# Third stage of a two-layer kernel: row scaling and output norm on ScalarE, whole-bank adds on VectorE

## The diff under test

ScalarE now applies the output norm (`on = oc * rstd - mean * rstd`, the bias `o_nb` from VectorE) and multiplies the eight gathered tiles by the routing weights, in place. VectorE then multiplies `on` by the norm's weight row and adds `on` and the two weighted blocks to x, each over 128x512 at once. ScalarE's new steps stand between `part_of_qk(b, 0)` and `part_of_qk(b, 1)`, and between the copy into `gwT` and `part_of_qk(b, 2)`.

```diff
+                def o_apply(b):                                  # ScalarE
+                    act.wait_ge(C["onb_ok"], b + 1)
+                    for t in range(NT):
+                        nc.scalar.activation(on[:, t], oc[:, t], ACT.Identity, scale=nmo.rstd[:, t:t + 1],
+                                             bias=o_nb[:, t:t + 1]).then_inc(C["on_ok"], 1)
+
+                def f_weigh(b):
+                    act.wait_ge(got[b % 2], 16 * 2 * NT * (b // 2 + 1))
+                    for k in range(2):
+                        for t in range(NT):
+                            nc.scalar.activation(ffn[:, b % 2, k, t], ffn[:, b % 2, k, t], ACT.Copy,
+                                                 scale=w_two[:, b, k, t:t + 1]).then_inc(C["ffn_ok"], 1)
...
                     y_apply(1)
                     o_rsqrt(0)
+                    o_apply(0)
+                    f_weigh(0)
                     x_rsqrt(0)
...
                     part_of_qk(b, 0)
+                    if nxt is not None:
+                        o_apply(nxt)
                     part_of_qk(b, 1)
                     act.wait_ge(C["v_ps"], b + 1)
                     nc.scalar.copy(v_all[:, b * NT:(b + 1) * NT].rearrange("p t d -> p (t d)"), banks[7][:]).then_inc(C["v_ok"], 1)
                     act.wait_ge(C["gwT_ps"], b + 1)
                     nc.scalar.copy(gwT[0:E], banks[6][0:E, :]).then_inc(C["gwT_ok"], 1)
+                    if nxt is not None:
+                        f_weigh(nxt)
                     part_of_qk(b, 2)
...
                 def o_apply(b):                                  # VectorE
                     refined(nc, dve, own1, nmo, C["ro"], b + 1)
-                    for t in range(NT):
-                        i = own1.did(nc.vector.scalar_tensor_tensor(on[:, t], oc[:, t], nmo.mv[:, t, 0:1], no_rows[:, 0],
-                                                                    ALU.subtract, ALU.mult))
-                    own1.after(i)
+                    nc.vector.scalar_tensor_tensor(o_nb[:], nmo.mv[:, :, 0], -1.0, nmo.rstd[:], ALU.mult, ALU.mult).then_inc(C["onb_ok"], 1)
 
                 def x_stats(b):
 
-                    dve.wait_ge(got[b % 2], 16 * 2 * NT * (b // 2 + 1))
+                    rows = tiles_of(x1, b)
+                    dve.wait_ge(C["on_ok"], NT * b + NT)
+                    own1.now(nc.vector.tensor_tensor(on[:], on[:], no_rows[:, 0].unsqueeze(1).broadcast_to([P, NT, DM]), ALU.mult))
+                    own1.now(nc.vector.tensor_tensor(rows, on[:], rows, ALU.add))
                     for k in range(2):
-                        for t in range(NT):
-                            if k:
-                                own1.after(own1.n - NT + 1)
-                            i = own1.did(nc.vector.scalar_tensor_tensor(tile_of(x1, b, t), ffn[:, b % 2, k, t], w_two[:, b, k, t:t + 1],
-                                                                        tile_of(x1, b, t), ALU.mult, ALU.add))
-                    own1.after(i)
+                        dve.wait_ge(C["ffn_ok"], 2 * NT * b + NT * (k + 1))
+                        own1.now(nc.vector.tensor_tensor(rows, ffn[:, b % 2, k], rows, ALU.add))
                     assert own1.n == FFN_AT, own1.n
-                    for t in range(NT):
-                        i = own1.did(nc.vector.scalar_tensor_tensor(tile_of(x1, b, t), on[:, t], nmo.rstd[:, t:t + 1],
-                                                                    tile_of(x1, b, t), ALU.mult, ALU.add))
-                    own1.after(i)
                     norm_stats(nc, dve, own1, gap, nmx, lambda t: tile_of(x1, b, t), C["vx"])
```

More of the change, by code:

```diff
@@ L45 @@
 DVE_A1, DVE_A2 = 21, 53
-DVE_C1, DVE_C2 = 40, 46
+DVE_C1, DVE_C2 = 28, 46
 REGION = NB * S + P
-DVE_FIRST, COUNTS_AT, IDX_AT, FFN_AT = 13, 18, 33, 24
+DVE_FIRST, COUNTS_AT, IDX_AT, FFN_AT = 13, 18, 33, 16
 ROWS = E * (REGION + P)
@@ L1322, in two_layers_kernel @@
             y_nb = wb("y_nb", [P, TT])
+            o_nb = wb("o_nb", [P, NT])
             x_nb = wb("x_nb", [P, NT])
@@ L1326, in two_layers_kernel @@
             names = ("vy", "ry", "vo", "ro", "vx", "rx", "yn_ok", "yT_ps", "yT_ok", "out_ps", "out_ok", "x2_ok", "x2T_ps", "x2T_ok", "lg_ps", "lg_ok", "sh_ok", "ex_ok", "gw_ok", "gwT_ps", "gwT_ok", "bias_ps",
-                     "bias_ok", "ex_ps", "mix_ok", "qk_ps", "qk_ok", "minus_ok", "bv_ok", "bv_ps", "nb_ok", "kept", "v_ps", "v_ok",
+                     "bias_ok", "ex_ps", "mix_ok", "qk_ps", "qk_ok", "minus_ok", "bv_ok", "bv_ps", "nb_ok", "onb_ok", "on_ok", "ffn_ok", "kept", "v_ps", "v_ok",
                      "own_y", "own_1", "own_2", "own_ac")
```

## The program it belongs to

```python
# end of layer 0, x: (8, 512, 128)
y = layernorm(y, ln_w, ln_b)
y = jnp.einsum('ble,de->bld', y, out_proj_w)
y = jnp.clip(y, -10.0, 10.0)
y = layernorm(y, no_w, no_b)                 # the output norm
x = x + y + moe_out + shared_out             # moe_out: two expert rows a token, weighted
# start of layer 1
xn = _layernorm(x)
q, k, v = proj(Wq, bq), proj(Wk, bk), proj(Wv, bv)          # from xn
logits = xn @ gate_w.T + gate_b              # top 2 of 8, softmax
out = sum over e of gate_score[e] * (xn @ expert_w[e] + expert_b[e])
```

## The kernel as it stood

| what | value |
| --- | --- |
| median of 3 executions | 1181.7 us (1181.47 to 1183.45) |
| the profiled execution | 1181.12 us, its span 1179.4 us |
| VectorE busy, whole span | 981.7 us, 83% |
| ScalarE busy, whole span | 761.8 us, 65% |
| VectorE's four L1602 adds, first and last start | 441.4 and 615.5 us, 7 sequences apart |
| idle of VectorE before L1654, at its seven bias adds with a wait | 1.9 us in total, the longest 0.3 us |

### One profiled run, no edit

How to read it: one execution, slowest core, us unless ns; L and a number is a source line. 1 busy time by engine, 2 the same in 40 slices (tenths; PEclk the granted TensorE clock), 3 DMA queues, 4 the chain that set the end, 5 groups by cost and what they waited for, 6 DMA issues and landing times. The chain is left out here.

```text
span 1179.4 us, 27398 instructions
## 1 busy us (share of the span) xinstructions
PE 1061.6 (90%) x8135; PEld 736.8 (62%) x8143; DVE 981.7 (83%) x3363; ACT 761.8 (65%) x1537; POOL 296.0 (25%) x757
## 2 busy tenths in 40 slices
PE   6999999969999946877768999999999999999997
PEld 4777777769766634454434666666666666666664
DVE  6777777759777656888887999999999999999996
ACT  3444444413455534445434999999999999999995
POOL 2444444540000054322400221222222222212211
PEclk9999999969999967799988999999999999999999
DMA  7411111110222213332332011111111111111110
GB/s 188 137 46 46 46 48 49 51 46 11 60 81 80 84 44 92 102 125 86 98 119 70 29 35 42 50 39 41 36 50 42 41 37 35 51 42 43 36 44 11
DMA packets 79668, 71.14 MB, mean 60 GB/s; under 512 B 11897, under 2 KB 73234, under 8 KB 79522
## 3 DMA queue, kind: packets, MB, share of 16 engines
q1 hardware_dynamic: 75026, 59.92, 16.5%
q0 software_dynamic: 4496, 9.45, 2.8%
HBM read 42.47 MB, written 26.87 MB: 59 GB/s over the span
## 5 line engine op out<-in xcount | busy, mean ns | idle before, releaser
L1853 ACT ACTIVATE pr<-sm,nmx 128x512 f32<-128x512 f32 x512 | 355.8, 721 | 37.0 <-POOL nmx L1898 32.2
L1866 DVE CUSTOM_DVE_ANT_0 sm<-bank,mask 128x512 f32<-128x512 f32 x512 | 341.0, 684 | 32.1 <-PE bank L1803 21.1
L1822 PE MATMUL bank<-ident,pr 128*128 128x128 f32 x2048 | 319.3, 278 | 9.6 <-ACT pr L1853 4.9
L1822 PEld LDWEIGHTS bank<-ident,pr 128*128 128x128 f32 x2048 | 235.2, 141 | 119.8 <-issue 86.6
L1898 POOL TENSOR_SCALAR nmx<-mx 128x1 f32<-128x1 f32 x512 | 106.6, 208 | 473.4 <-DVE mx L1866 400.4
L1803 PE MATMUL bank<-kx,qx 72*128 72x512 bf16 x512 | 196.3, 384 | 3.0 <-PEq L1307 3.0
L1874 DVE COPY y_all<-bank 128x512 f32<-128x512 f32 x256 | 175.6, 686 | 1.6 <-PE bank L1822 1.6
L1835 ACT COPY y_all<-bank 128x512 f32<-128x512 f32 x256 | 146.4, 572 | 6.7 <-PE bank L1822 5.8
L1765 PE MATMUL bank<-y_all,vpad 128*32 128x256 f32 x2048 | 136.8, 385 | 0.9 <-DVE y_all L1874 0.9
L1379 POOL DMA_INDIRECT ffn<-ys_d,slots x64 | 61.3, 958 | 248.6 <-POOLq L1000 159.4
L1430 PE MATMUL bank<-ew,x2T 128*128 128x512 f32 x128 | 71.7, 699 | 31.9 <-DVEq L1637 31.9
(11 more groups left out here) (293 smaller groups left out, 1646.7 us busy)
## 6 DMA issues: line engine op xcount, KB each, us to landing
qx<-q_d SPq DMA_DIRECT2D x128, 72.0 KB
kx<-k_d SPq DMA_DIRECT2D x128, 72.0 KB
mask<-mirror_d SPq DMA_DIRECT2D x16, 448.0 KB, 5.0
q_d<-parts SPq DMA_DIRECT2D x40, 128.0 KB
xr<-xs_d SPq DMA_DIRECT2D x72, 64.0 KB, 1.8
ys_d<-yo SPq DMA_DIRECT2D x72, 64.0 KB, 1.7
xs_rows_d<-xs SPq DMA_DIRECT2D x8, 512.0 KB
k_d<-parts SPq DMA_DIRECT2D x24, 128.0 KB
```

Source lines behind the costliest of these rows:

```text
L1822: i = pe.transpose(bank_of(k)[:, kt * P:(kt + 1) * P], pr[:, k % 4, kt * P:(kt + 1) * P], ident[:])
L1853: nc.scalar.activation(pr[:, n % 4], sm[:, n % 4], ACT.Exp, bias=nmx[:, n % 4:n % 4 + 1]).then_inc(D["pr_ok"], 1)
L1866: nc.vector.tensor_tensor_reduce(sm[:, n % 4], banks[n % 3], mask[:, h, first:first + S], 1.0, -3e38, ALU.mult, ALU.max, mx[:, n % 4:n % 4 ...
```

## Timing with the edit

The edit cost 0.8% of the run time.

The changed kernel takes 1189.95 us (median of four executions, 1189.55 to 1192.39), the kernel before 1181.59 us in the same comparison. The medians differ by 8.4 us. The ratio, estimated over all executions and so not exactly the quotient of the medians, is 1.008 with a 95% interval of 1.0067 to 1.0092: slower. The profiled execution has a span of 1188.0 us, 8.6 more than before, and VectorE is busy for 969.4 us where it was 981.7.

What follows compares the result with a forecast made beforehand. VectorE was taken to set the third stage's pace, about 25 us a sequence. Added to the kernel before (1181.59 us), 10 us over seven sequences and 1.4 us in the first gave 1193 us, range 1186 to 1198.

Steps and rivals of the forecast that it cites:

- the mechanism: Third stage: the output norm moves into ScalarE's list ahead of the bias matmul VectorE waits for; seven sequences lengthen.
- VectorE's work: Third stage: 4.47 us a sequence taken away, 3.05 us put back; VectorE gains 1.4 us a sequence by busy time.
- The delay on ScalarE: Norm between second and third eviction: 1.65 us of activations plus about 0.3 us for the bias vector; bias result 1.9 us later.
- VectorE arrives about 1.0 us earlier and gains nothing by it: Before the bias add: VectorE reaches its wait about 1.0 us earlier, while the bias result comes 1.9 us later.
- The strongest way to the other side: Bias matmul's wait not tied to ScalarE, or TensorE catches up: 1.4 us a sequence gained, about 1172 us; faster, chance 0.06.
- Net 1.4 us a sequence, 10 us in all: Seven sequences: 1.9 us delay less 0.5 us, as adds behind the wait shrink from 3.4 to 2.9 us.
- The first sequence: Third stage's first sequence: nothing hides ScalarE's twelve activations (5 us) in series before the last add; another 1.4 us.
- The weighing hides: Behind the gwT copy: ScalarE's weighing of the gathered rows, 3.3 us, should end before VectorE needs it.

## Afterwards

### Why the prediction was right, and where it was not

**The main cause.** The change is slower because ScalarE applies the output norm between the second and the third eviction, ahead of the copies that the bias matmul waits for. VectorE's idle time before the bias adds rose from 3.4 to 23.5 us. With the norm moved behind the copies and nothing else altered, the kernel took 1182.43 us, 1.2 us more than the kernel before where the change took 8.4 more. With the norm alone on ScalarE the same move took the time from 1197.35 to 1184.12 us, 16.1 and 3.6 us above the kernel before. And four useless activations at that place in the kernel before cost 6.5 us (1187.71 against 1181.23).

**Two other causes do not carry it.** That the new activations and adds cost the time wherever they stand is refuted by the moved norm, and by the weighing, which is a gain by itself (1173.97 us). TensorE's granted clock is not the cause either: with the four useless activations the executions had mean clocks of 0.960 and 0.961 and took 1185.22 to 1190.14 us, while the kernel before, at 0.952 to 0.964 in the same comparison, never took more than 1182.99; and the changed kernel at 0.961 and 0.962 still took 1186.91 and 1185.46 us. The clock can add to the loss: in one trace two sequences ran at half clock for 14 and 10 us and were long, in another no such stretch came.

**Forecast 1193 us, in a range of 1186 to 1198; measured 1189.95.** The direction, the mechanism and the range held; the size was 11.4 us where 8.4 came.

**VectorE's work.** It was to shrink by 1.4 us a sequence. In the windows of single sequences it shrank from 21.0 to 19.3 us, 1.75: the new operations were priced right (0.72 us each with hand-over), but the forecast counted their hand-overs as work, while busy time leaves them out and counts the overlap of the small bias operation with the next one only once.

**The delay on ScalarE.** 1.9 us was forecast for the bias result: 1.65 of activations and 0.3 for the bias vector. The copy into gwT came 1.56 us later. The wait for the vector was 0.26 us and the group 1.65 us, so both parts were right. What was missed is that the groups overlap by about 0.1 us at their seams and that a gap of 0.13 us between the four evictions and the copy behind them, there in the kernel before, vanishes in the longer list.

**VectorE arrives about 1.0 us earlier and gains nothing by it.** It did arrive 1.1 us earlier. This was the step that mattered most: from the root of the norm's variance to the bias add it takes 5.27 us before and 5.26 with the norm moved out of the way, and VectorE's operations are not in this chain. Of the work taken from VectorE only what stands behind the bias add could shorten a sequence. The strongest way to the other side, 1172 us, by a wait not tied to ScalarE or a TensorE that catches up later, did not come: even with the norm out of the way the bias adds still waited 1.37 us each, and the time stayed at 1182 us.

**Net 1.4 us a sequence, 10 us in all.** This is the term that was too large. In a sequence without disturbance the bias result comes 1.56 us later, and from the start of the bias add to the end of the adds behind it 4.09 us became 3.60, as forecast. That is 1.07 us a sequence, 7.5 in seven, and the missing 0.34 us is that of the delay.

**The first sequence.** 1.4 us was forecast for the activations that nothing hides there. From VectorE's first add of the stage to its first use of the root in the norm of x it took 19.68 us before and 20.45 and 20.44 in two traces of the changed kernel: 0.8 us. VectorE waits 1.7 us for the norm and 0.6 for the weighed rows there, and its own shorter work gives back the rest. This term was nearly twice too large.

**The sum.** 7.5 and 0.8 make 8.3 us, against the 8.4 measured. That they meet so closely is partly luck, since other things that were not forecast go both ways. A 128x8 copy of VectorE that meets GpSimd's memset took 3.3 us where it took 1.77 (+1.5). Half-clock stretches lengthened single sequences, the last one by 2.8 us in one trace and not at all in the other. Against them, idle time elsewhere on VectorE goes down when the bias comes late: the waits for the experts' banks, the router's logits and the output projection together fell by 3.5 us with the change (17.6 to 14.1) and by 5.3 us with the useless activations alone, while the bias wait rose by 9.0 there. The seven steps between the first and the last bias add grew by 6.5 us in one trace of the changed kernel and by 4.9 in another.

**The weighing hides.** It did: ScalarE weighs eight tiles in 2.44 us behind the copy into gwT, VectorE waits for them once (0.6 us), and with the weighing alone on ScalarE the kernel took 1173.97 us, 7.3 us less than before. This half is the good one, and the forecast did not price it by itself. Eight 128x128 operations of 2.19 us in all became two of 0.72 each: 0.75 us a sequence, 6 us in the eight. The Trainium skill (VectorE: DVE Perf Modes, "The TRN2 errata") puts it so that a single large tile pays the fixed latency once and many small tiles pay it each; 0.69 us for 512 columns against 1.14 us for four times 128 in the traces agrees.

**What stays open.** The place is worth 7.2 us with the weighing on ScalarE and 12.5 us without. The full delay would be 7 x 1.56 = 11 us, and the longer collision with the memset adds 1.5 us in the first pair (3.30 against 1.79) and 0.6 in the second (2.83 against 2.21), so the first value is 5 us too small. The kernel with norm and weighing on ScalarE behind the copies should by its trace be some 3 us faster than before, and its median is 1.2 us slower. The two kernels with the norm behind the copies spread over 11 and 12 us, the kernel before over 4 us in the same comparisons, and the missing microseconds are of that size. Why they spread more was not tried.

### What to carry to other kernels

When work moves to an engine that is idle on average, look at the exact place in its list and at who waits for what stands behind it: four activations of 0.4 us each, ahead of a copy that another engine's chain waits for, cost 6.5 us over seven sequences with no other change. Work taken from the busiest engine ahead of a wait is worth nothing if the chain that ends the wait does not run through that work; count only what stands behind it. Try the halves of such a change apart: here the weighing alone gains 7.3 us and the norm alone loses 16.1, so the kernel to keep is the one with the weighing alone.

### What the runs showed of the hardware that was not expected

- A VectorE copy of 128x8 elements, 0.17 us by itself, took 1.3 to 3.3 us in every kernel when it met GpSimd's memset of 128x4096 (3.53 us), and ended within 0.04 us of it. How much depends on when in the memset it starts (0.27 us after the memset's start it took 3.30 us, 1.79 us after it 1.77), so it grows or shrinks with any shift of the sequences against each other.
- TensorE's granted clock fell to half at least once in nearly every sequence of this stage, mostly for about 4 or 7 us and about when it had been idle, as before the last expert matmuls (4.42 us idle in one sequence of the kernel before). Behind the first bias add, one execution of the changed kernel had stretches of 14 and 10 us at half clock, another none longer than 7, and the kernel with the norm alone between the evictions one of 10.5.
- The executions of the changed kernel with the norm moved behind the copies order themselves roughly by that clock: 1177.05 us at a mean of 0.962, 1189.26 us at 0.946. Those of the kernel before with the four useless activations do not: they took 1185.22 to 1190.14 us at 0.960 and 0.961.
